# Two attention layers and experts on one core: values' low part one unit earlier, and TensorE's other work of a unit ahead of turning

## The diff under test

TensorE does a unit's table entries ahead of turning the probabilities of six units ago, not behind it. ScalarE takes the high part of values, and v, ahead of the unit's exponentials. VectorE takes the low part of values one unit behind the product, not two. In layer 0 v is turned in unit 6, not 5. In layer 1 the rows of the next batch are normalised in the first units of the third step of a batch, not late in its second.

```diff
 OWN = (
     ...
-     3: [("split_o", 1, -1), ("values", 2, -1)], 4: [("split_o", 2, -1), ("project", T_K, 1)], 5: [("turn_v", 0, 0)],
-     6: [("split_o", 3, -1), ("project", 0, 1)], 7: [("values", 3, -1)], 8: [("project", 1, 1)],
+     3: [("split_o", 1, -1), ("values", 2, -1)], 4: [("split_o", 2, -1), ("project", T_K, 1)],
+     6: [("turn_v", 0, 0), ("split_o", 3, -1), ("project", 0, 1)], 7: [("values", 3, -1)], 8: [("project", 1, 1)],
 ...
 NORM_MIDDLE_B = (
 ...
-                 *spread("norm_rows", 1, (19, 20, 22, 24)), ("rows", 2, 11, 0), ("rows", 2, 19, 1),
+                 *spread("norm_rows", 2, (2, 4, 6, 8)), ("rows", 2, 11, 0), ("rows", 2, 19, 1),
 ...
 # TensorE
                 if n < ALL_UNITS:
                     scores(n)
-                if 0 <= n - LAG < ALL_UNITS:
-                    turn(n - LAG)
                 for kind, which, of in EVENTS.get(n, []):
                     if kind == "project":
                         project(of, which)
 ...
                     elif kind == "rows":
                         turn_rows(which, of)
+                if 0 <= n - LAG < ALL_UNITS:
+                    turn(n - LAG)
 ...
 # ScalarE
                 if 0 <= n - LAG < ALL_UNITS:
                     take_turned(n - LAG)
-                if n < ALL_UNITS:
-                    exponentials(n)
                 for kind, which, of in EVENTS.get(n - 1, []):
                     if kind == "values":
                         take_values(of, which)
                 for kind, which, of in EVENTS.get(n, []):
+                    if kind == "turn_v":
+                        take_v(of)
+                if n < ALL_UNITS:
+                    exponentials(n)
+                for kind, which, of in EVENTS.get(n, []):
                     if kind == "project":
                         take_projection(of, which)
-                    elif kind == "turn_v":
-                        take_v(of)
 ...
 # VectorE
                 if 0 <= back < ALL_UNITS:
                     normalise(back)
-                for kind, which, of in EVENTS.get(n - 2, []):
+                for kind, which, of in EVENTS.get(n - 1, []):
                     if kind == "values":
                         take_values(of, which)
-                for kind, which, of in EVENTS.get(n - 1, []):
                     if kind == "project" and which != T_V and layer(of) == 0:
                         rotate(of, which)
```

## What the kernel has to compute

```python
# x: 4 batches x 512 rows x 256, float32
x = x + layernorm(attn0(layernorm(x)))    # RMSNorm, q/k/v with bias, RoPE, 16 heads of 128, 4 kv heads, causal
x = x + layernorm(ffn(layernorm(x)))
# ffn: h = x + attn1(rmsnorm(x))          # 32 heads of 64, 8 kv heads, causal
#      return h + moe(rmsnorm(h))         # 8 experts, top 2, relu(t@w1) * (t@w3) @ w2
# attn: softmax(mask(q k^T)) v, then the output projection
```

## Baseline

| | us |
|---|---|
| median of 3 runs (lowest, highest) | 2138.55 (2138.38, 2143.84) |
| profiled execution, its own time | 2135.32 |
| its span in the trace | 2133.4 |
| TensorE busy (PE) | 1849.9 (87%) |
| VectorE busy (DVE) | 1607.8 (75%) |
| ScalarE busy (ACT) | 1309.1 (61%) |
| GpSimd busy (POOL) | 1216.4 (57%) |

### Profiler output for the unedited kernel

The page is one execution under the profiler, slowest core; times in us unless marked ns, Lnnn a source line. Parts: engine busy times, 40 slices in busy tenths (PEclk is TensorE's granted clock), DMA queues, the critical chain, the costliest instruction groups (busy, mean ns, idle before and its releaser), DMA issues.

```text
span 2133.4 us, 38294 instructions
## 1 busy us (share of the span) xinstructions
PE 1849.9 (87%) x12142; PEld 1468.3 (69%) x12142; DVE 1607.8 (75%) x3685; ACT 1309.1 (61%) x3728; POOL 1216.4 (57%) x1299
## 2 busy tenths in 40 slices
PE   5888899889998999999999999999841999999980
PEld 3666676666666766766666667667641999999980
DVE  6888878887887688788878877787651777777756
ACT  3556555655556676777777777777611676666650
POOL 5534533533354877777677767676207555555645
PEclk9999999999999999999999999999955999999995
DMA  5001100110001100000000000000005555555523
GB/s 217 25 25 30 46 25 26 35 41 25 25 26 41 35 26 26 26 26 25 26 26 26 26 26 26 26 26 11 11 18 212 179 207 206 195 191 189 190 82 112
DMA packets 83269, 147.38 MB, mean 69 GB/s; under 512 B 4656, under 2 KB 60464, under 8 KB 82736
## 3 DMA queue, kind: packets, MB, share of 16 engines
q1 hardware_dynamic: 80048, 137.14, 18.7%
q0 software_dynamic: 3072, 8.39, 1.2%
HBM read 127.16 MB, written 18.35 MB: 68 GB/s over the span
## 4 chain that ended last, share of the span: by engine, by line
PE 55%; DVE 20%; ACT 9%; POOL 8%; issue 8%; DMA 0%; ACTq 0%; POOLq 0%; DVEq 0%
PE bank L791 6%; PE bank L776 5%; PE bank L766 5%; PE bank L881 4%; PE bank L883 4%; PE bank L882 4%; DVE negmax L1159 4%; DVE probs L1171 4%; PE bank L786 3%; PE bank L806 3%; PE bank L762 3%; PE bank L808 3%; PE bank L807 3%; ACT probs L985 2%; DVE times_sin L1146 2%
## 5 line engine op out<-in xcount | busy, mean ns | idle before, releaser
L985 ACT ACTIVATE probs<-bank,negmax 128x128 f32<-128x128 f32 (+3 forms) x768 | 414.1, 539 | 278.0 <-DVE negmax L1159 275.9
L1159 DVE TENSOR_REDUCE negmax<-bank 128x1 f32<-128x128 f32 (+3 forms) x768 | 364.0, 474 | 148.1 <-PE bank L768 148.0
L1171 DVE TENSOR_SCALAR probs<-probs,rinv 128x128 f32<-128x128 f32 (+3 forms) x768 | 475.2, 619 | 0.1
L996 ACT ACTIVATE probsT<-bank 128x128 f32<-128x128 f32 (+3 forms) x768 | 343.0, 447 | 189.1 <-PE bank L776 186.1
L776 PE MATMUL bank<-identity,probs 128*128 128x128 f32 x1920 | 344.2, 278 | 27.2 <-ACT probsT L996 19.0
L593 POOL TENSOR_TENSOR times_cos<-projected,cosT 128x512 f32<-128x512 f32 x80 | 109.7, 1372 | 299.9 <-ACT projected L962 299.7
L776 PEld LDWEIGHTS bank<-identity,probs 128*128 128x128 f32 x1920 | 208.4, 142 | 82.3 <-issue 43.2
L881 PE MATMUL bank<-slot_hi,w_hi 128*128 128x256 f32 x736 | 210.5, 286 | 2.0 <-DVE slot_lo L1330 2.0
L882 PE MATMUL bank<-slot_lo,w_hi 128*128 128x256 f32 x736 | 208.7, 284 | 0.0
L883 PE MATMUL bank<-slot_hi,w_lo 128*128 128x256 f32 x736 | 208.7, 284 | 0.0
L626 POOL TENSOR_TENSOR q_hl<-projected,ones 64x512 fp32r<-64x512 f32 x128 | 136.7, 1068 | 121.7 <-issue 111.1
(11 more groups left out here) (184 smaller groups left out, 5119.5 us busy)
## 6 DMA issues: line engine op xcount, KB each, us to landing
w_even<-w_in_dram SPq DMA_DIRECT2D x36, 1024.0 KB, 7.0
w_odd<-w_in_dram SPq DMA_DIRECT2D x33, 1024.0 KB, 7.0
w_qkv<-wa_in_dram SPq DMA_DIRECT2D x16, 768.0 KB, 4.4
w_qkv<-wb_in_dram SPq DMA_DIRECT2D x16, 768.0 KB, 4.3
w_o<-oa_in_dram SPq DMA_DIRECT2D x16, 512.0 KB, 3.7
w_o<-ob_in_dram SPq DMA_DIRECT2D x16, 512.0 KB, 3.8
slot_tok<-slot_rows SPq DMA_DIRECT2D x23, 256.0 KB, 9.5
slot_results<-result SPq DMA_DIRECT2D x23, 256.0 KB, 2.2
```

The lines of the kernel that those rows point to most:

```text
L985: act.activation(probs[:, i, 0:w], score_bank[unit % N_SCORE][:, 0:w], ACT.Exp, bias=negmax[:, i:i + 1], accum_out=rowsum[:, i:i + 1]).the ...
L996: act.activation(probsT[:, j % 2, i, 0:q + 1, q * P:(q + 1) * P], turn_bank[unit % N_TURN][:, 0:(q + 1) * P].rearrange("p (k n) -> p k n", ...
L1159: dve.tensor_reduce(negmax[:, i:i + 1], score_bank[unit % N_SCORE][:, 0:(Q_ORDER[unit % QT] + 1) * P], AX_X, ALU.max, negate=True).then_in ...
L1171: dve.tensor_scalar(probs[:, i, 0:w], probs[:, i, 0:w], rinv[:, i:i + 1], None, ALU.mult)\
```

## Measured

The edit cost 1.3% of the run time.

The changed kernel took 2166.1 us (2161.78 to 2167.88, 4 runs) against 2138.47 us (2134.29 to 2143.84): ratio 1.0127, 95% interval 1.0106 to 1.0148. It is 27.6 us slower.

The account below looks back on a forecast made before the run. The prediction took TensorE to bound both attention layers (busy 180.4 and 188.4 of 200 us), so only its idle time could be won. Its terms were 2138.6 - 47.1 - 6 + 21 = 2106 us, range 2078 to 2142.

Parts of the forecast that it names:

- The 47.1 us for the value bank: TensorE's own stream, layer 0: waits for the value bank, 34.2 us at v and 12.9 at normalised rows, should vanish.
- The 21 us given back: ScalarE starts later behind other work; scores' 13.2 us waits and VectorE's 23.9 for the high part grow, costing 21 us.
- The 6 us at the turn banks: TensorE waited 19.0 us for turn banks; ScalarE gets longer to empty one, counted as 6 us won.
- The other side: Layer 0: 64 low parts each hold VectorE 1.17 us, 75 us against 47.1 won, giving 2166 us; slower 0.16.

## Looking back

### Why the prediction was wrong

**The main cause.** The kernel became 27.6 us slower because two halves of the change meet on VectorE. TensorE now makes the turned tile (the transposed probabilities) only after a unit's other work; ScalarE copies that tile ahead of the high part of values (their rounded copy, from which VectorE makes the low part); and VectorE now wants the high part in that very unit, one behind the product, and holds still until it comes, up to 2.3 us at a time within layer 1. In the passage of the trace that was followed it is then late with the maxima of the next units, ScalarE with their exponentials and with v, and TensorE stands. With ScalarE's copy of the high part moved ahead of that of the turned tile, and nothing else, the changed kernel took 2109.8 us in place of 2166.1. Each half alone did little: with TensorE's old order put back 2121.5 us, with the low part put back two units behind 2131.8 us. Taken from the kernel with only the rows moved (2127.7), these two are -6.2 and +4.2 us, a sum of 2125.7; together they came to 40 us more than that. (Both also have v turned in unit 6 and ScalarE's high part and v ahead of the exponentials, so the sum counts these twice; neither was run alone.) The loss lies in layer 1, which lasted 869.6 us against 836.7 with only the rows moved; each of the three cures brought it to 834 to 844.

The 56 us that the early copy of the high part won are more than the 40 lost. By the traces 26 of them come in layer 1. Another 24 come in layer 0, which the change as written had left level and which now ends at 695.5 us in place of 719.2: a gain that was there to be had, and not a loss repaired.

**The 47.1 us for the value bank.** The prediction took TensorE's waits for the bank that values, v and rows share as gone, because the low part, which frees it, moves a unit earlier and v one later. 34.9 of the 47.1 us stayed (16.6 to turn v, 18.3 to turn rows). This step failed because a unit earlier in VectorE's program was not a unit earlier in time. For v it was ScalarE's copy that came late, behind the turned tile: with the high part ahead of it the wait fell to 2.9 us. The low part's own move did not help: with it put back two units behind and v still one unit later, the wait was 8.9 us. For the rows it was more than that, since 14.4 us stayed even then. In four of the changed kernel's eight waits for it, 3.0 us and more each, ScalarE's copy was done and VectorE still busy with the rotation of a projection; in the other four, 1.5 us each, the high part itself came behind an output projection.

**The 21 us given back.** The prediction said that three score banks hide most of ScalarE's lateness. They did hide the late exponentials: scores waited 17.1 us for them, 13.2 before, and in the kernel with the high part moved (2109.8 us), where exponentials still stand behind the late copy, 10.7. What was undersized is VectorE's wait for the high part, 23.9 us before and 172.0 after; this is the step that turned the gain into a loss. In the followed passage the banks do not cover it, because VectorE's maxima, which the exponentials need, come late. The sum of the wait is not its price: with TensorE's old order it is still 133.4 us, in a kernel of 2121.5. Together with the late turned tile it cost about 40 us, an estimate from the two halves above, in place of a part of 21.

**The 6 us at the turn banks**, which ScalarE has longer to empty, had the right direction: TensorE's wait went from 19.0 to 9.0.

**The other side, as the prediction put it**, 64 low parts in layer 0 that each hold VectorE for 1.17 us, had the right mechanism. Its 2166 us is the measured time by accident. The holds did come in layer 0, 46 waits of 92.2 us, but layer 0 came out level (719.2 us against 714.0 and, with only the rows of layer 1 moved, 718.9), and layer 1, which it did not charge, lost 22.9 us. The price per hold was a mean of waits in the old order; in the new one a projection or an output stands ahead of the copy, and the wait was 1.58 us each over both layers.

**What was not counted.** The moved rows: alone they made the kernel 10.0 us faster (2127.7 us). Without them the changed kernel's loss would be expected nearer 38 us, an estimate that adds the two.

The forecast of 2106 us is, within 4 us, the time of the changed kernel with the high part taken first. That does not make it right: it took another order on ScalarE, and the rows, worth 10.0 us alone, are in that kernel and not in the sum.

The largest new wait of TensorE was no guide either. The Trainium skill, "Perfetto Trace Analysis", section "Optimization Strategy", says to find the gaps on the engine that matters and what releases them. Followed for one step it leads to v's projection, 24.8 us; with the turning of v one unit later that wait was gone and the kernel took 2166.9 us, as much as with it. Here the chain had to be followed three steps back, from the copy of v over an exponential and a maximum to VectorE's 2.32 us.

### What to carry to other kernels

When an operation is moved earlier in one engine's program, look up what the engine that feeds it has in front of it there, and whether another part of the change has just made that later. Two moves that cost little or nothing alone can together make an engine hold still for whose results the others wait; the place to mend it was the order on the engine between them. A wait that is removed where it shows, and not where it begins, can turn up again a few instructions on.

### What the runs showed of the hardware that was not expected

In the passage of the changed kernel VectorE's division of a 128x384 tile took three times as long as the same one in the kernel with the late low part. In the timeline of the changed kernel:

```profile
1099.78 2.15 POOL L626 TENSOR_TENSOR q_hl<-projected,ones 64x512 fp32r<-64x512 f32 x2 [4.69 <-issue]
...
1099.85 1.19 DVE L1172 TENSOR_SCALAR probs<-probs,rinv 128x384 f32<-128x384 f32 x1
```

and in that with the late low part:

```profile
1084.96 0.41 DVE L1172 TENSOR_SCALAR probs<-probs,rinv 128x384 f32<-128x384 f32 x1
```

The slow one started 0.07 us after an operation of GpSimd; around the fast one GpSimd had nothing until 1086.36. The Trainium skill, "SBUF — State Buffer", section "Who interferes with whom", says that VectorE in its two-port mode and GpSimd shut each other out of a shared port pair for whole instructions; these rows agree in that the division beside GpSimd's operation was the slow one, 1.19 us against 0.41; they do not show the port. So a delay on VectorE can also push its work under that of GpSimd. But in the kernel with the late low part it was another division that met the same operation (128x128 in 0.78 us at 1086.69, 0.40 us in the changed kernel at 1101.62), and the whole busy time of VectorE is about the same in the two, 1562.6 us in the changed kernel and 1569.8. No part of the loss was traced to this.

The shortest of the first score matmuls of layer 1 took 279 ns in every kernel where TensorE turns first, and 363 ns where it turns last and scores follow the turning directly. In the kernel before, such a matmul of 256 columns took 279 or 280 ns behind a projection or an output; behind turned probabilities it took 364 ns there too, and behind a product with values 384. What this costs the kernel was not measured.
